# Small matmul results in fixed PSUM places, an earlier token transpose and fewer ones products in a four-layer recurrence

### What is the reference?

```python
def _mamba2(x, in_w, conv_w, conv_b, dt_bias, A_log, Dp, norm_w, out_w):
    zxbcdt = jnp.einsum('bld,de->ble', x, in_w)
    z = zxbcdt[..., :D_INNER]
    xBC = zxbcdt[..., D_INNER:D_INNER + CONV_DIM]
    dt = jax.nn.softplus(zxbcdt[..., -NHEADS:] + dt_bias)
    xp = jnp.pad(xBC, ((0, 0), (D_CONV - 1, 0), (0, 0)))
    xBC = _silu(conv_b + sum((xp[:, k:k + L, :] * conv_w[k] for k in range(D_CONV))))
    xs = xBC[..., :D_INNER].reshape(Bb, L, NHEADS, HEADDIM)
    Bm = xBC[..., D_INNER:D_INNER + D_STATE]
    Cm = xBC[..., D_INNER + D_STATE:]
    dA = jnp.exp(dt * -jnp.exp(A_log))
    dBx = dt[..., None] * xs
    # scan over t: h = h * dA_t + dBx_t B_t;  y_t = h C_t
    y = y + Dp[None, None, :, None] * xs
    y = y.reshape(Bb, L, D_INNER) * _silu(z)
    y = y * jax.lax.rsqrt(jnp.mean(y * y, axis=-1, keepdims=True) + EPS) * norm_w
    return jnp.einsum('ble,ed->bld', y, out_w)
for i in range(4):                      # x: 8 sequences of 256 tokens, 128 wide
    xn = _layernorm(x, ln_w[i], ln_b[i])
    x = x + _mamba2(xn, ...)
```

### What does the change do?

Three small results leave the rotating banks: the decay ends and the steps go to the first 32 columns of bank 5 (which the transposed `xs` also uses), and the transposed decays to bank 7 (which the output product also uses). Banks 0 and 1 then rotate over BC, X0, XT, Z0, X1, Z1. The tokens of unit M + 2 are transposed, and the decay ends computed, in the even half instead of the odd; the transposed decays open the odd half. Z0 is computed ahead of the output product in the odd half, and BC ahead of it in the even half. The two halves of the squares are added on GpSimd (`squares`), and TensorE then multiplies the sum with the column of ones: two matmuls in place of four for each half. The two skip products (diagD) of a half are issued one behind the other. VectorE's and GpSimd's orders are changed to fit: the softplus chain runs ahead of `weights`, `normalise` right behind it, `steps_in` and `tokens_low` behind `statistics`.

```diff
+    endsp, stepsp, acrossp = ps[:, 5, 0:16], ps[:, 5, 16:32], ps[0:48, 7, 0:P]
...
-    BC, X0, X1, Z0, Z1, CU, XT, AT, DT = range(9)
+    BC, X0, Z0, X1, Z1, XT = range(6)
     order = []
     for M in range(-3, UNITS):
-        for p, M_, part in ((0, M + 1, BC), (0, M + 1, X0), (1, M + 1, CU), (1, M + 2, XT), (1, M + 1, AT), (1, M + 1, X1),
-                            (1, M + 1, Z0), (1, M + 1, Z1), (1, M + 2, DT)):
-            if 0 <= M_ < UNITS:
-                order.append((part, M_))
+        for part, U in ((BC, M + 1), (X0, M + 1), (XT, M + 2), (Z0, M + 1), (X1, M + 1), (Z1, M + 1)):
...
-            if part <= Z1:
+            if part == XT:
+                pe.wait_ge(s["xh_sb"], U + 1)
+            else:
                 pe.wait_ge(s["silu_sb"], 5 * U + part + 1)
-            else:
-                pe.wait_ge(s[{CU: "cu_sb", XT: "xh_sb", AT: "low_sb", DT: "x4_ready"}[part]], U + 1)
...
-                pe.wait_ge(s["silu_sb"], 5 * M + 3)
+                if p == 0:
+                    pe.wait_ge(s["x4_ready"], min(M + 2, UNITS))
+                else:
+                    pe.wait_ge(s["cu_sb"], min(M + 2, UNITS))
+                pe.wait_ge(s["silu_sb"], 5 * M + X1 + 1)
...
                 l, par = h // 8, h % 2
-                pe.wait_ge(s["sq_ready"], h + 1)
+                pe.wait_ge(s["sum_ready"], h + 1)
                 wait(pe, s["x_done"], h)
                 for i in range(2):
-                    for c in range(2):
-                        pe.matmul(ssqp[:, i, :], m.sq[:, par, c * 256 + i * P:c * 256 + i * P + P], mem.ones[:],
-                                  start=(c == 0), stop=(c == 1))
+                    pe.matmul(ssqp[:, i, :], m.sum[:, par, i * P:i * P + P], mem.ones[:], start=True, stop=True)
                 for i in range(2):
                     for c in range(2):
...
-            def decay_ends(U):
+            def decay_ends(U, g):
                 a = m.au[:, U % 2, 0:16].rearrange("p (j i h) -> p j i h", j=2, i=2)
                 pe.wait_ge(s["a_ready"], U + 1)
-                shared_free(pe, CU, U)
-                bank = shared(CU, U)
-                pe.matmul(bank[:, 0:8], mem.upto[:], a[:, :, 1, :], start=True, stop=True)
-                pe.matmul(bank[:, 8:16], mem.after[:], a[:, :, 0, :], start=True, stop=True).then_inc(s["cu_mm"], 1)
+                wait(pe, s["dtx_ready"], g + 1)
+                pe.wait_ge(s["x4_ready"], U + 1)
+                pe.matmul(endsp[:, 0:8], mem.upto[:], a[:, :, 1, :], start=True, stop=True)
+                pe.matmul(endsp[:, 8:16], mem.after[:], a[:, :, 0, :], start=True, stop=True).then_inc(s["cu_mm"], 1)
...
-            def decays_across(U):
+            def decays_across(U, g):
                 pe.wait_ge(s["cu_sb"], U + 1)
-                shared_free(pe, AT, U)
...
-            def steps_of(U):
+                wait(pe, s["x_done"], g - 1)
+                pe.transpose(acrossp, m.au[:, U % 2, :], ident[:]).then_inc(s["aT_mm"], 1)
+
+            def steps_of(U, g):
                 pe.wait_ge(s["xnT_sb"], U + 1)
-                shared_free(pe, DT, U)
+                wait(pe, s["dtx_ready"], g + 1)
+                wait(pe, s["cu_sb"], U)
                 for q in range(4):
-                    last = pe.matmul(shared(DT, U)[:, 4 * q:4 * q + 4], m.xnT[:, q * P:(q + 1) * P], in_all[:, U // 4, 640:644],
...
                 for c in range(2):
-                    out = Yp[:, c * 256:c * 256 + 256]
-                    pe.matmul(out, mem.diagD[:, l, c, :], m.xs[:, M % 2, c, p * 256:p * 256 + 256], start=True, stop=False)
+                    pe.matmul(Yp[:, c * 256:c * 256 + 256], mem.diagD[:, l, c, :], m.xs[:, M % 2, c, p * 256:p * 256 + 256],
+                              start=(c == 0), stop=False)
+                for c in range(2):
...
-                                         M21[:, h * P:h * P + P], start=False, stop=True)
+                                         M21[:, h * P:h * P + P], start=False, stop=(c == 1))
...
             for M in range(-3, UNITS):
                 for p in range(2):
                     g, U = 2 * M + p, M + 1
+                    if p == 1 and exists(U):
+                        decays_across(U, g)
                     if M >= 0:
                         begin(g, M, p)
+                    if p == 0 and exists(U):
+                        conv(U, BC)
+                    if p == 1 and exists(U):
+                        conv(U, Z0)
                     if g >= 1:
+                        if p == 1 and exists(U):
+                            pe.wait_ge(s["low_sb"], U + 1)
                         output(g - 1)
                     if M >= 0:
                         carried(g, p)
                     if p == 0 and exists(U):
-                        conv(U, BC)
                         conv(U, X0)
-                    if p == 1 and exists(U):
-                        decay_ends(U)
-                    if p == 1 and exists(U + 1):
+                        decay_ends(U, g)
+                    if p == 0 and exists(U + 1):
                         tokens_across(U + 1)
                     if p == 1 and exists(U):
-                        decays_across(U)
-                        for part in (X1, Z0, Z1):
-                            conv(U, part)
+                        conv(U, X1)
+                        conv(U, Z1)
                     if p == 1 and exists(U + 1):
-                        steps_of(U + 1)
+                        steps_of(U + 1, g)
                     if M >= 0:
                         product(g, M, p)
...
@@ -1315,13 +1324,12 @@
                     if p == 0 and exists(U):
                         silu(U, BC)
                         silu(U, X0)
-                    if p == 1 and exists(U):
                         a.wait_ge(s["cu_mm"], U + 1)
-                        a.activation(m.au[:, U % 2, 32:48], shared(CU, U)[:, 0:16], ACT.Exp).then_inc(s["cu_sb"], 1)
-                    if p == 1 and exists(U + 1):
+                        a.activation(m.au[:, U % 2, 32:48], endsp, ACT.Exp).then_inc(s["cu_sb"], 1)
+                    if p == 0 and exists(U + 1):
                         tokens_out(U + 1)
                     if p == 1 and exists(U):
-                        for part in (X1, Z0, Z1):
+                        for part in (Z0, X1, Z1):
                             silu(U, part)
...
             for M in range(-3, UNITS):
                 for p in range(2):
                     g, U = 2 * M + p, M + 1
+                    if p == 1 and exists(U):
+                        decays_split(U)
                     if M >= 0:
                         begin(g, M, p)
+                    if p == 0 and exists(U):
+                        softplus(U)
                     if g >= 1:
                         mean_square(g - 1)
                     if M >= 0:
                         weights(g)
-                    if p == 1 and exists(U):
-                        decays_split(U)
+                    if p == 0 and exists(U + 1):
+                        normalise(U + 1)
                     if g >= 1:
                         residual(g - 1)
-                    if p == 0 and exists(U):
-                        softplus(U)
+                    if p == 1 and exists(U + 2):
+                        statistics(U + 2)
                     if p == 1 and exists(U + 1):
+                        steps_in(U + 1)
                         tokens_low(U + 1)
                     if p == 1 and exists(U):
                         v.wait_ge(s["silu_sb"], 5 * U + 1)
                         v.tensor_copy(m.CT[:, U % 2, :], m.BC[64:P, U % 2, :]).then_inc(s["ct_ready"], 1)
-                    if p == 1 and exists(U + 2):
-                        statistics(U + 2)
-                    if p == 1 and exists(U + 1):
-                        steps_in(U + 1)
                     if M >= 0:
                         gated(g, M, p)
-                    if p == 0 and exists(U + 1):
-                        normalise(U + 1)
...
+            def squares(h):
+                par = h % 2
+                gp.wait_ge(s["sq_ready"], h + 1)
+                wait(gp, s["so_mm"], h - 1)
+                gp.tensor_tensor(m.sum[:, par, :], m.sq[:, par, 0:256], m.sq[:, par, 256:512], ALU.add).then_inc(s["sum_ready"], 1)
...
             def spread(U):
-                hl = mem.high_low[:].rearrange("p (o t) -> p o t", o=1)
                 gp.wait_ge(s["low_sb"], U + 1)
-                wait(gp, s["carry_mm"], 2 * U)
+                wait(gp, s["ab_mm"], 2 * U)
                 gp.tensor_tensor(m.blkA[:].rearrange("p (k t) -> p k t", k=8), mem.maskA[:], hl.broadcast_to([P, 8, P]),
                                  ALU.mult).then_inc(s["blk_ready"], 1)
+
+            def spread_carry(U):
+                wait(gp, s["carry_mm"], 2 * U)
                 gp.tensor_tensor(m.blkU[:].rearrange("p (k t) -> p k t", k=4), mem.maskU[:], hl.broadcast_to([P, 4, P]),
                                  ALU.mult).then_inc(s["blkU_ready"], 1)
```

(54 more changed lines are left out.)

### What does the profiler show before the change?

One profiled execution on the slowest core, in us unless ns is written; L12 is line 12 of the kernel. 1 busy time (PEld: TensorE's weight loads), 2 busy tenths in 40 slices (PEclk: granted clock), 3 DMA queues, 4 the chain that ended last, 5 costly groups with the idle time before them and its releaser, 6 DMA issues. The chain is left out here.

```text
span 1321.1 us, 22944 instructions
## 1 busy us (share of the span) xinstructions
PE 1181.1 (89%) x8242; PEld 966.6 (73%) x8242; DVE 815.7 (62%) x2361; ACT 618.3 (47%) x1207; POOL 409.7 (31%) x443
## 2 busy tenths in 40 slices
PE   4899999984999999928999999999999729999996
PEld 3677677764999999926777777777777519999996
DVE  3667677753465455355777877777767454565644
ACT  2577777761343444414544545445445204545542
POOL 1354554543213311052442432343222234121101
PEclk9799999996999999968999999999999858999999
DMA  3200000003000000010000000000000022000000
GB/s 78 62 1 0 0 0 0 1 4 85 25 18 1 1 1 1 1 40 9 1 25 1 1 25 1 1 1 1 0 1 0 1 64 65 1 3 7 9 1 17
DMA packets 23627, 18.39 MB, mean 14 GB/s; under 512 B 3400, under 2 KB 22384, under 8 KB 23536
## 3 DMA queue, kind: packets, MB, share of 16 engines
q1 hardware_dynamic: 23536, 17.19, 4.5%
HBM read 16.13 MB, written 1.05 MB: 13 GB/s over the span
## 5 line engine op out<-in xcount | busy, mean ns | idle before, releaser
L625 DVE SCALAR_TENSOR_TENSOR tokens_a<-ps,gates,tokens_a 128x128 f32<-128x128 f32 x512 | 144.1, 344 | 212.0 <-PE ps L521 209.1
L313 POOL TENSOR_TENSOR probs<-probs,rden 128x1024 f32<-128x1024 f32 x64 | 121.3, 1895 | 145.3 <-DVE rden L291 145.3
L418 POOL TENSOR_TENSOR norm<-norm,neg_half 128x4 f32<-128x4 f32 x36 | 36.7, 1018 | 361.2 <-DVE norm L414 361.2
L551 ACT ACTIVATE tokens_b<-ps,cols 128x512 f32<-128x512 f32 x128 | 81.1, 684 | 125.0 <-PE ps L513 125.0
L551 ACT ACTIVATE f_hidden<-ps,cols 128x512 f32<-128x512 f32 x128 | 81.1, 684 | 101.5 <-PE ps L513 101.5
L521 PEld LDWEIGHTS ps<-f_W,f_hidden 128*128 128x128 f32 x1024 | 124.4, 192 | 5.2
L521 PEld LDWEIGHTS ps<-e_W,tokens_b 128*128 128x128 f32 x1024 | 124.0, 192 | 5.0
L521 PE MATMUL ps<-f_W,f_hidden 128*128 128x128 f32 x1024 | 124.6, 275 | 0.0
L242 ACT ACTIVATE probs<-ps,nm 128x256 f32<-128x256 f32 x256 | 118.3, 482 | 13.3 <-DVE nm L285 13.3
L521 PE MATMUL ps<-e_W,tokens_b 128*128 128x128 f32 x1024 | 124.4, 275 | 0.0
L1198 PE MATMUL ps<-m_xh,m_Wh 128*128 128x512 f32 x192 | 82.4, 429 | 28.5 <-ACT m_xh L1304 20.6
(11 more groups left out here) (228 smaller groups left out, 2776.3 us busy)
## 6 DMA issues: line engine op xcount, KB each, us to landing
e_W<-in_L_ffn_w_dram SPq DMA_DIRECT2D x32, 128.0 KB, 2.5
f_W<-in_L_ffn_w_dram SPq DMA_DIRECT2D x32, 128.0 KB, 2.3
m_cw<-in_L_attn_conv_w_dram SPq DMA_DIRECT2D x4, 768.0 KB, 4.1
in_all<-in_L_attn_in_w_dram SPq DMA_DIRECT2D x1, 1288.0 KB, 7.2
x_all<-in_L_attn_X_dram SPq DMA_DIRECT2D x4, 256.0 KB, 3.9
out_dram<-x_all SPq DMA_DIRECT2D x4, 256.0 KB, 2.3
Wq<-in_L_attn_Wq_dram SPq DMA_DIRECT2D x1, 512.0 KB, 5.3
Wpost<-in_L_attn_Wpost_dram SPq DMA_DIRECT2D x4, 128.0 KB, 5.4
```

Source lines behind the costliest of these rows:

```text
L313: g.tensor_tensor(slot, slot, rden[:, j1 % 4, :].rearrange("p (w o) -> p w o", o=1).broadcast_to([P, W, 256]), ALU.mult).then_inc(s["n_rea ...
L551: last = a.activation(self.mem.hidden[:, k % 2, h, :], self.H[:, k % 2, h, :], self.func, bias=self.bias_of(n, h))
L625: last = v.scalar_tensor_tensor(out=acc[:, t, :], in0=self.Y[:, j % 2, t * P:(t + 1) * P], scalar=self.gates(of)[:, t, gate:gate + 1], in1 ...
```

### How fast was the old version?

| What | Before |
|---|---|
| median of three runs | 1322.59 us (1322.57 to 1322.69) |
| the profiled execution's own time | 1322.86 us |
| its span | 1321.1 us |
| mean granted TensorE clock, share of full | 0.944 |
| TensorE matmul busy, whole span | 1181.1 us, 89% |
| VectorE busy | 815.7 us, 62% |
| ScalarE busy | 618.3 us, 47% |
| GpSimd busy | 409.7 us, 31% |
| first and last decay product (line 1145) of the recurrent stage | 609.5 and 1040.1 us |

### What happened to the run time?

Run time went down by 4.6%.

The changed kernel takes 1262.85 us (median of four runs, 1262.41 to 1263.11) against 1322.64 us before. The ratio is 0.9544 (95% interval 0.9528 to 0.9561), so it is 59.8 us faster, twice what was forecast and outside the range. The profiled execution has a span of 1261.1 us, 60.0 us less than before, so the traces show the whole difference.

What follows compares the result with a forecast made beforehand. TensorE was taken to set the recurrent stage's pace, busy 390.27 of 414.60 us. About 41 us out of its queue and waits, less 11 us for a new wait, gave 30 us: 1292 us, range 1280 to 1308.

Steps and rivals of the forecast that it cites:

- the sum for this part: Recurrent stage, new order and fixed places: 20.6 us of token wait plus 4 us of clock less 11 us, 14 us.
- The wait for the copied tokens: First convolution product of the odd half: its 15 waits for tokens copied out by ScalarE, 20.6 us, all go.
- Skip products in a row: TensorE's skip products, 44.3 us busy: fewer changes between full and half tiles save 3 us.
- The ones products: TensorE's 256 records of 30.6 us: half go, 13 to 15 us, the GpSimd addition ending before TensorE needs it.
- The clock, 4 us back: Recurrent stage at mean clock 0.98: about 8 us lost to the lower level, 4 us of it back.
- A new wait of 0.7 us in every unit: Even half, token transpose: VectorE ends its work about 0.7 us after TensorE arrives, 11 us over 16 units.
- The subtraction of the tokens: VectorE, 2.44 us beside a GpSimd product of 2.37 us: parting them frees VectorE in the odd half, no direct gain.

### Why was the prediction wrong?

The prediction said that TensorE sets the pace of the recurrent stage, that the change takes time out of its queue and its waits, and that the kernel would end at 1292 us (1280 to 1308). It ended at 1262.85 us. Direction and place were right; the gain of 59.8 us was twice the 30 us forecast.

**The main cause** of the measured gain is the new order of the work with the fixed places for small results: it keeps TensorE from standing still in the odd half, the second sequence of each of the stage's 16 units. With the other two parts put back (the skip products with diagD apart again, four products with the column of ones in each half again), the kernel took 1285.45 us, so this part is worth about 38 us of the 60. The larger share of it is the earlier tokens: moved alone, in the kernel before, they gave 1294.61 us, 29.1 us less.

**The step that failed most** is the sum for this part. It counted 20.6 us for the wait for the copied tokens and 4 us of clock, less 11 us for a new wait, 14 us in all, against 38 us measured. It put at nothing every loss that the list of waits does not show, some 17 us; the clock was 2 us too small and the new wait 6 us too large. Almost all of the remaining error is the skip products, 3 us forecast and 10.5 us measured.

- *The wait for the copied tokens, 20.6 us taken off whole.* It was the right wait and it went. But the list of waits counts only the time idle ahead of one product. With only the order and the places changed, an undisturbed unit went from 27.71 to 25.17 us, 2.54 us less, of which that wait is 1.39. The odd half had also paid 0.36 us because VectorE's scan was late for the carry product (the one with blkU), 0.30 us at a rotating bank ahead of the second Z part, 0.22 us at the transposed decays, and about 0.3 us in small steps. These waits are short in the list or absent, and only the start-to-start distances show them. Together they are 1.15 us, an estimated 17 us in 15 units.
- *Skip products in a row, 3 us.* The forecast named the changes between full-array and half-width products, which fits the runs, and its size was off: with them put apart again the kernel took 1273.39 us, 10.5 us more, and in the kernel before alone they took 0.69 us off each unit. That is 0.34 us a half, 32 halves. The forecast guessed 3 us from the group's busy time of 44.3 us instead. Swapping the two skip products changed nothing (1262.30 us), which speaks against the other reading, that adding to columns just written is slow. What is left is the changes between full-array and 64-column products, two a half instead of four; the start and stop flag that the row also saves were not run apart. The Trainium skill agrees in kind: "TensorEngine Tiling (Array Packing)", Key Properties, says that a change of the tiling mode drains TensorE. The estimate from these traces is about 0.17 us a change.
- *The ones products, 13 to 15 us.* With four of them again and no addition on GpSimd the kernel took 1273.99 us, 11.1 us more; a unit was 0.9 us longer, which over 16 units is the 14 us forecast. The missing part is mostly a clock drop of 2.6 us in the first even half, which the profiled run happened not to have. This size was about right.
- *The clock, 4 us back.* The kernel before fell to the lower level six times between its first and last decay product, at about 1.5 us each, 9 us; the changed kernel fell once, for 2.6 us. So about 6 us came back, not 4. With the tokens moved alone there was no drop from 620 to 1015 us, where the kernel before had four. The gain of a removed wait that the clock follows is the wait and the drops.
- *A new wait of 0.7 us in every unit, 11 us.* It came with nearly that length, but in six units only, five times 0.65 us and once, in the first, 2.15 us: 5.3 us in all. That the length agrees is luck. By the count VectorE would be late everywhere, but in the undisturbed unit below it ends normalising at 671.90 us and the token transposes follow at 672.13 us without a wait; part of the miscount is the softplus chain, 2.28 us there instead of the 2.71 us counted. The six units are just those (the first two of each of the first three layers' four) in whose even half GpSimd prepares a piece of the next layer's convolution weights. In five of them the four normalising instructions are the longer ones, 2.12 us beside the weight products against 1.16 us in a unit where only a short pair runs. In the first unit it is mostly the softplus chain, 3.94 us beside them, and normalising takes 1.11 us.

VectorE of the changed kernel in a unit with the wait, and GpSimd at the same time:

```profile
838.20 2.12 DVE L1440 TENSOR_SCALAR m_xn<-tokens_a,m_mv,m_rstd 128x128 f32<-128x128 f32 x4
```

```profile
837.31 1.02 POOL L1489 TENSOR_TENSOR m_cw<-m_cw,in_all 128x384 f32<-128x384 f32 x1
838.39 0.51 POOL L1490 CAST m_Wh<-m_cw 128x384 fp32r<-128x384 f32 x1
838.98 1.00 POOL L1491 TENSOR_TENSOR m_Wl<-m_cw,m_Wh 128x384 fp32r<-128x384 f32 x1
```

VectorE in a unit without it:

```profile
670.74 1.16 DVE L1440 TENSOR_SCALAR m_xn<-tokens_a,m_mv,m_rstd 128x128 f32<-128x128 f32 x4
```

VectorE in the first unit:

```profile
614.12 3.94 DVE L1393 SCALAR_TENSOR_TENSOR m_poly<-m_poly,m_eu 128x16 f32<-128x16 f32 x9
```

A normalising instruction lasts 341 ns in the median and up to 1169 ns beside GpSimd. The subtraction of the tokens shows the same: it fell from 2467 to 680 ns in the median once it no longer ran beside GpSimd's mask product. Over the 16 units that is most of the 32 us by which VectorE's busy time fell between the first and the last decay product (319.3 to 287.2 us). No matmul waits for this subtraction within the stage in either trace, so it gave no direct gain, as forecast. The Trainium skill ("SBUF — State Buffer", Who interferes with whom) describes a port pair that VectorE and GpSimd share and that one of them holds for a whole instruction while the other is blocked, and the trace agrees: 1169 ns is a normalising instruction and most of a GpSimd product of 1.0 us. No run here parted the weight preparation from the normalising, so that this causes the 5.3 us is read from the trace and not tested.

Added up: the order is 38.2 us (1323.7 less 1285.45) and skip and ones products together are 22.6 us (1285.45 less 1262.85). The sum of 60.8 us is 1 us over the 59.8 us measured because the kernel before took 1 us more in the second set of runs. The two smaller parts are 21.6 us taken one by one (10.5 and 11.1) and 22.6 us together, so they nearly add. How the 9.2 us between the tokens moved alone (1294.61) and the whole order (1285.45) split between the fixed places and the other reorderings was not run. By the timelines an undisturbed unit is 0.9 us shorter with the whole order (25.17 against 26.09 us), some 14 us in all: 0.3 us is the bank ahead of the second Z part and 0.4 us the transposed decays, which start 0.64 us after the decay ends when only the tokens are moved. The new waits of the token transposes, which the kernel with only the tokens moved doesn't have, take 5 us of it back.

### What carries over to other kernels?

When the bounding engine is near 94% busy, lay one period of it end to end by start times before summing rows: the distances between starts show changes of array shape, late scans and bank turns that the wait list leaves out, and what the change takes out of them, multiplied by the number of periods, is the better forecast. When an instruction is moved in another engine's order, count what it no longer stands ahead of, not only what it now waits behind. Separate the clock drops from the edit's own saving by comparing undisturbed periods.

### What did the runs show of the hardware?

- A change between full-array products and 64-column products on TensorE cost an estimated 0.17 us: regrouping that removed two of four changes per half took off 0.34 us, in both kernels in which it was tried, and in the changed kernel in either order of the two skip products. That one start flag fewer has no part in it was not tested.
- TensorE's clock fell to the lower level after idle times of only 1.4 us, but not each time: between the first and the last decay product of the kernel before there are 14 such waits, with drops behind four of them. One drop there came behind a wait of only 0.94 us early in the first unit, and the changed kernel's wait of 0.96 us early in its first unit had none. Kernels that differ by a few short waits therefore differ by one to three drops of about 1.5 us as well, more than a run's own spread (15.6 us measured for an edit worth 11).
- Four 128x128 normalising instructions on VectorE went from 1.16 to 2.12 us beside GpSimd products of 1.0 us, and a 128x512 subtraction from 0.68 to 2.47 us beside one of 2.4 us.
